# Two-block tower on one core: heads of a pair in one product each, gathers spread over the pairs

## The diff under test

Latents: one product of both sequences (256 columns) for the query latents and one for the key latents, in a bank each; so for queries, keys and values, with one copy out for both. They stand between the expert products. The second transpose to the recurrence, the taps and their products come later in the next pair's turn. Gathers are issued one or two sequences at a time in the turns of the pairs -1 to 3, and domains are routed pair by pair (the conversion on GpSimd); GpSimd's program is written out for all pairs.

```diff
-            def gather(pair):
-                for b in (2 * pair, 2 * pair + 1):
-                    for dst, table in ((hidden[:, b, :], emb_table), (dom_i[:, b:b + 1], domain_map)):
...
+            def gather(b):
+                for dst, table in ((hidden[:, b, :], emb_table), (dom_i[:, b:b + 1], domain_map)):
+                    pool.indirect_dma_start(
+                        out=dst, out_offset=None, in_=table,
+                        in_offset=bass.IndirectOffsetOnAxis(ap=ids_sb[:, b:b + 1], axis=0)
+                    ).then_inc(gathered[b // 2 % 3], 16)
+            AMID, BEHIND = {-1: (2, 3), 0: (4, 5), 1: (8,), 2: (11,), 3: (14,)}, {
+                0: (6, 7), 1: (9, 10), 2: (12, 13), 3: (15,)}
...
                 if front:
-                    if isinstance(i, int):
-                        pool.wait_ge(gathered[i + 1], 64)
+                    pool.wait_ge(gathered[(i + 1) % 3], 64 * ((i + 1) // 3 + 1))
                     for u in (0, 1):
                         wait(pool, baseT_done, fbefore)
                         pool.tensor_copy(x_tok[:, u, :], seq(hidden, i + 1, u)).then_inc(base_copied, 1)
-                if not back:
-                    gather(1)
+                    wait(pool, routed_set, i + 1)
+                    pool.tensor_copy(dom_f[:], dom_i[:, 2 * i + 2:2 * i + 4]).then_inc(domains_copied, 1)
                 if rec:
+                    rstd_of(2, 1, before)
                     convolved(i, 1, 0, 2)
-                if first:
-                    gather(2)
+                gather_amid(i)
                 if front:
                     rstd_of(0, 0, fn[0])
                     rstd_of(0, 1, fn[1])
-                if first:
-                    gather(3)
                 if back:
                     rstd_of(1, 0, n[0])
-                if first:
-                    gather(4)
-                if back:
+                    gather_behind(i, 0)
                     rstd_of(1, 1, n[1])
-                    if first:
-                        gather(5)
+                    gather_behind(i, 1)
                     rstd_of(2, 0, n[0])
-                    if first:
-                        gather(6)
...
-                    rstd_of(2, 1, n[1])
-                if first:
-                    gather(7)
-                    pool.wait_ge(gathered[2], 64 * (PAIRS - 2))
-            over_pairs(pool, body)
+            for i in range(-1, PAIRS):
+                body(i, front=i < PAIRS - 1, back=i >= 0, rec=i > 0)
... TensorE
+                def heads(x, w, done):
+                    pe.wait_ge(lat_ready, fn[x])
                     for c in range(KD):
-                        last = mm(pfront[u][:, c * T:(c + 1) * T], w[:, c * 128:(c + 1) * 128], x,
-                                  start=True, stop=True)
-                    last.then_inc(done, 1)
+                        last = mm(pfront[x][:, 2 * c * T:2 * (c + 1) * T], w[:, c * 128:(c + 1) * 128],
+                                  latT[:, x].rearrange("p u t -> p (u t)"), start=True, stop=True)
+                    last.then_inc(done, 2)
+                def compress(x, w):
+                    pe.wait_ge(nT_ready, fn[1])
+                    for k in range(KD):
+                        last = mm(pfront[x][:, 0:2 * T], w[:, k, :], nT[:, :, k, :],
+                                  start=(k == 0), stop=(k == KD - 1))
...
-                        transposes(pfront[u], x_tok[:, u, :]).then_inc(baseT_done, 1)
+                        transposes(pfront[1][:, u * D:(u + 1) * D], x_tok[:, u, :]).then_inc(baseT_done, 1)
                 if back:
                     scores(0, range(QUARTERS))
...
+                if rec:
+                    recurrence_transposed(1, behind=1)
                 if front:
                     expand(0)
                 if rec:
-                    recurrence_inputs()
+                    ranks_behind()
+                if front:
+                    expand(1)
                 if back:
                     scores(1, (0, 1))
-                if front:
-                    expand(1)
                 if back:
                     scores(1, (2, 3))
-                    if rec:
-                        delta(0, 2, 1, pback[1])
                     probs_transposed(0, 0)
+                if rec:
+                    inputs_behind()
                 if front:
                     masked_transposed(0)
                 if back:
                     probs_transposed(0, 1)
                 if front:
                     masked_transposed(1)
+                if rec:
+                    delta(0, 2, 1, pback[1])
...
                 if front:
-                    compress(0)
+                    compress(0, wdq_sb)
+                    compress(1, wdkv_sb)
...
                     experts(0, 2)
+                if front:
+                    heads(0, wuqT_sb, q_done)
+                if back:
                     gate_transposed(0)
                     gate_input(1)
                     experts(0, 3)
                     expert_bias(0)
+                if front:
+                    heads(1, keff_sb, k_done)
+                if back:
                     gate(1)
...
                 if front:
-                    compress(1)
-                    heads(0, lat_ready, wuqT_sb, latT[:, 0, 0, :], q_done)
-                    heads(1, lat_ready, wuqT_sb, latT[:, 1, 0, :], q_done)
-                    heads(0, q_ready, keff_sb, latT[:, 0, 1, :], k_done)
-                    heads(1, q_ready, keff_sb, latT[:, 1, 1, :], k_done)
-                    values(0)
-                if back:
+                    values()
+                if last_pair:
                     recurrence_transposed(1)
-                if front:
-                    values(1)
... ScalarE: queries() for both ahead of gate_transposed(0), keys() for both ahead of gate(1)
... VectorE
+                if front:
+                    route()
+                if back:
+                    maxima(0, range(QUARTERS))
                 if rec:
                     convolved(0, 0, 2, 1, conv_dve, TAPS * i - TAPS)
-                if back:
-                    maxima(0, range(QUARTERS))
                 if front:
                     expanded(0)
-                if rec:
-                    projected(0, 2, 1)
-                if back:
-                    weights(0)
+                if back:
                     maxima(1, (0, 1))
                 if front:
                     expanded(1)
                 if back:
                     maxima(1, (2, 3))
+                    probs_out(0, 0)
+                    if rec:
+                        projected(0, 2, 1)
+                    probs_out(0, 1)
                     if rec:
                         deltas(0, 2, 1, pback[1])
-                    for g in range(3):
-                        probs_out(0, g)
+                    weights(0)
+                    probs_out(0, 2)
                     weights(1)
...
                     attention_out(0)
                     weights(5)
+                    weights(6)
                     ln_apply(1, 0, n[0], seq(hidden, i, 0), n2_tok[:, 0, :])
-                    weights(6)
...
                     weights(8)
+                    weights(9)
                     ln_apply(1, 1, n[1], seq(hidden, i, 1), n2_tok[:, 1, :])
...
                     mix(1)
+                    if front:
+                        values()
...
-                if front:
-                    values(0)
-                    values(1)
-                if back:
-                    weights(9)
```

More of the change, by code:

```diff
@@ L92, in tower @@
         dom_i = sb("dom_i", [T, SEQS], I32)
-        dom_f = sb("dom_f", [T, SEQS])
+        dom_f = sb("dom_f", [T, 2])
         dom_no = sb("dom_no", [T, DOMAINS])
-        routed = sb("routed", [T, SEQS, DOMAINS])
+        routed = sb("routed", [T, 2, DOMAINS])
         ident = sb("ident", [128, 128])
@@ L225, in tower @@
         dve_set = sem("dve_set")
-        route_step = sem("route_step")
+        domains_copied, routed_set = sem("domains_copied"), sem("routed_set")
         prep_pe = sem("prep_pe")
@@ L247, in tower @@
         yT_ready, yT_back = sem("yT_ready"), sem("yT_back")
-        y_done, y_rsum, y_scaled, h2_done = sem("y_done"), sem("y_rsum"), sem("y_scaled"), sem("h2_done")
+        y_done, y_step, h2_done = sem("y_done"), sem("y_step"), sem("h2_done")
         xn2T_done, n2T_ready = sem("xn2T_done"), sem("n2T_ready")
@@ L401, in _, with gather_amid, gather_behind @@
         def _(pool):
-            def gather(pair):
-                for b in (2 * pair, 2 * pair + 1):
-                    for dst, table in ((hidden[:, b, :], emb_table), (dom_i[:, b:b + 1], domain_map)):
[L407 to L410, removed]
+            def gather(b):
[6 more added lines that the diff above has]
+                0: (6, 7), 1: (9, 10), 2: (12, 13), 3: (15,)}
+            def gather_amid(i):
+                for b in AMID.get(i, ()):
+                    gather(b)
+            def gather_behind(i, u):
```

(151 more changed lines are left out.)

12 lines of the change are left out of this document (removed).

## What the kernel has to compute

```python
h = emb[ids];  dom = domain_map[ids]                       # gathers by token id
for d in range(8): h += 0.1 * ((h0 @ W_exp[d].T) @ W_proj[d].T) * (dom == d)
n = layernorm(h)                                           # latent attention, 16 heads, causal
k_eff = (W_dq.T @ W_uq.T @ W_uk).reshape(16, 16, 128);  c_kv = n @ W_dkv.T
q = n @ W_dq.T @ W_uq.T
h += softmax((q . k_eff) @ c_kv.T / sqrt(16)) @ c_kv @ v_eff
n = layernorm(h)                                           # 8 experts, all computed
g = softmax(n @ gate_w + gate_b);  g = normalised(g * (g >= 0.1))
h += sum_e g[:, e] * (n @ expert_w[e] + expert_b[e])
x = layernorm(h)                                           # recurrence over 128 steps
p = (x + conv4(x)) @ in_w.T + in_b;  d = tanh(x @ dt_w.T + dt_b) @ tr_w.T
state = silu(d[t] + state) + p[t];  h += states @ out_w.T + out_b
x = layernorm(h)                                           # gated FFN on values rounded to fp4
h += linear4(silu(linear4(x, w_gate)) * linear4(x, w_up), w_down)
```

## Where the time went without the edit

| | |
|---|---|
| median of 3 runs | 624.18 us (622.8 to 624.62) |
| profiled execution | 621.62 us, span 619.6 us |
| PE busy | 539.5 us (87%) |
| PE weight loads | 324.9 us (52%) |
| VectorE (DVE) busy | 449.4 us (73%) |
| ScalarE (ACT) busy | 256.9 us (41%) |
| GpSimd (POOL) busy | 209.0 us (34%) |
| chain that ended last | PE 47%, DVE 13%, issue 11%, POOL 10%, ACT 10%, SPq 4% |

### One profiled run, no edit

One profiled execution on the slowest core, in us unless ns is written; L12 is line 12 of the kernel. 1 busy time (PEld: TensorE's weight loads), 2 busy tenths in 40 slices (PEclk: granted clock), 3 DMA queues, 4 the chain that ended last, 5 costly groups with the idle time before them and its releaser, 6 DMA issues.

```text
span 619.6 us, 9430 instructions
## 1 busy us (share of the span) xinstructions
PE 539.5 (87%) x3047; PEld 324.9 (52%) x3062; DVE 449.4 (73%) x1128; ACT 256.9 (41%) x797; POOL 209.0 (34%) x413
## 2 busy tenths in 40 slices
PE   2788969999998998998998998996279999999994
PEld 2555546555555555645645644652035655655653
DVE  1364757778778788787788778467568989889763
ACT  1363136236327326416515613821334555554431
POOL 6406561131213204114114114012226666664411
PEclk9997969999999999999999999997578999999997
DMA  6801100000000000000000000001400000000000
GB/s 184 263 3 35 35 17 1 2 0 0 0 0 0 0 0 0 0 0 0 0 0 0 0 0 1 2 2 36 91 9 0 19 17 10 17 16 12 19 17 17
DMA packets 13517, 12.75 MB, mean 21 GB/s; under 512 B 2795, under 2 KB 12724, under 8 KB 13492
## 3 DMA queue, kind: packets, MB, share of 16 engines
q1 hardware_dynamic: 12212, 10.34, 6.3%
q0 software_dynamic: 1280, 2.11, 1.2%
HBM read 8.25 MB, written 2.10 MB: 17 GB/s over the span
## 4 chain that ended last, share of the span: by engine, by line
PE 47%; DVE 13%; issue 11%; POOL 10%; ACT 10%; SPq 4%; DMA 2%; another core or an unknown queue 1%; DVEq 0%; POOLq 0%; ACTq 0%
PE psum L670 13%; ACT probs L1020 5%; PE psum L932 4%; SPq L391 3%; PE psum L610 3%; PE psum L962 3%; PE psum L588 3%; PE psum L763 3%; POOL hq L506 2%; DVE neg_max L1344 2%; POOL rstd L436 2%; POOL u_now L525 2%; PE psum L732 2%; POOL rstd L433 2%; DVE stats L1321 2%
## 5 line engine op out<-in xcount | busy, mean ns | idle before, releaser
L670 PE MATMUL psum<-expw_sb,n2T 128*128 128x512 f32 x256 | 119.3, 610 | 0.0
L433 POOL TENSOR_TENSOR rstd<-meanvar,ln_eps_col 128x1 f32<-128x1 f32 x64 | 17.7, 277 | 289.1 <-DVE meanvar L1325 288.9
L932 PE MATMUL psum<-wguT,n2T 128*128 128x512 f32 (+1 forms) x192 | 83.4, 586 | 0.0
L1020 ACT ACTIVATE probs<-psum,neg_max 128x128 f32<-128x128 f32 x256 | 69.1, 391 | 31.5 <-DVE neg_max L1344 31.3
L670 PEld LDWEIGHTS psum<-expw_sb,n2T 128*128 128x128 f32 x256 | 47.3, 195 | 47.7 <-issue 47.7
L932 PEld LDWEIGHTS psum<-wguT,n2T 128*128 128x128 f32 x192 | 38.3, 201 | 39.9 <-issue 34.7
L988 ACT ACTIVATE probsT<-psum 128x512 f32<-128x512 f32 (+2 forms) x88 | 39.7, 463 | 44.5 <-PE psum L624 26.0
L1344 DVE TENSOR_REDUCE neg_max<-psum 128x4 f32<-128x512 f32 x64 | 40.4, 682 | 18.4 <-PE psum L614 9.6
L962 PE MATMUL psum<-wdT,probsT 128*128 128x256 f32 x192 | 50.4, 406 | 0.1
L1406 DVE SCALAR_TENSOR_TENSOR acc<-psum,g_w,acc 128x256 f32<-128x256 f32 x96 | 42.1, 480 | 7.9 <-PE psum L670 2.0
L1164 ACT ACTIVATE probs<-u_now 64x16 f32<-64x16 f32 x128 | 27.3, 214 | 45.6 <-POOL u_now L525 29.8
(11 more groups left out here) (172 smaller groups left out, 1016.8 us busy)
## 6 DMA issues: line engine op xcount, KB each, us to landing
expw_sb<-in_expert_w SPq DMA_DIRECT2D x8, 256.0 KB
expw_sb<-hidden SPq DMA_DIRECT2D x16, 128.0 KB
result<-res SPq DMA_DIRECT2D x16, 128.0 KB
w_raw<-in_w_down SPq DMA_DIRECT2D x1, 704.0 KB
w_raw<-in_w_gate SPq DMA_DIRECT2D x1, 640.0 KB
w_raw<-in_w_up SPq DMA_DIRECT2D x1, 640.0 KB
wexp_sb<-in_w_expand SPq DMA_DIRECT2D x1, 256.0 KB
wproj_sb<-in_w_project SPq DMA_DIRECT2D x1, 256.0 KB
```

Of the source, the lines that this page charges most:

```text
L670: last = mm(pq[:, g, :], n2T[:, u, k, :], expw_sb[:, k, EPQ * g:EPQ * (g + 1), :].rearrange("p e n -> p (e n)"), start=(k == 0), stop=(k = ...
L932: last = mm(pgu[u][:, c0:c1], xqT[:, u, k, :], wguT[:, k, c0:c1], start=(k == 0), stop=(k == KD - 1))
L1020: last = nc.scalar.activation(probs[:, u, h, :], pq[:, g, j * T:(j + 1) * T], ACT.Exp, bias=neg_max[:, u, h:h + 1])
```

## Forecast, written ahead of the run

TensorE was taken to bound the loop of pairs, with a serial stretch at each change of pair. About 8 us over seven changes and 12 us in the first pair, together 20 us, gave 604 us, range 595 to 613.

## On the chip

Faster: a run takes 3.4% less time than it did.

The kernel takes 600.72 us, the median of 4 runs (599.54 to 605.41), against 624.29 us before in the same series: ratio 0.9663, 95% interval 0.9619 to 0.9706. The profiled execution took 600.67 us, its span is 598.7 us against 619.6 us.

The account below looks back on a forecast made before the run.

Parts of the forecast that it names:

- The first pair: Pair 0: gathers spread into idle GpSimd time remove stalls and lowered clock; 12 us counted beyond the loop's share.
- 2.1 of stall and 3 of clock: First pair, four gathers between two inverse deviations on GpSimd: 2.1 us of TensorE stall, about 3 us of lowered clock behind.
- 5.4 of wait and 3 of clock: End of first pair: 5.4 us of TensorE's long wait until the last gather lands, then 3 us of lowered clock.
- The change of pair: Last expert bias to first exponentials: 10.1 us before, some 5.5 us after, 4.5 us won before some comes back.
- The reason given: At the pair change: latents and heads move between expert products, second recurrence transpose and taps behind the scores; 4.5 us won.
- What the experts' stage gives back: Latents and heads, about 3 us, between experts, gaps hiding perhaps 1; projection store and first weight step ahead of residual add, 1.2.
- The loop's net: Pair-change gain less what comes back: about 1.2 us a pair, 8 us over seven changes.
- the sum: Whole kernel: 8 us over seven pair changes and 12 us in the first pair, together 20 us.
- The strongest way to slower: Products and VectorE steps delay the expert stage, 3 us a pair against the first pair's 12; near 633 us; slower 0.02.

## Afterwards

### Why the prediction was right, and which of its steps were not

The main cause of the gain is where the gathers stand in GpSimd's program. With the gathers alone moved into GpSimd's idle stretch, all else as before, the kernel took 609.05 us against 620.65, and its first two pairs 12.7 us less; with them alone put back into the new kernel it took 616.52 us, and its first pair 12.6 us more. The spans of these runs differ from those of the two kernels by 13.2 us (619.6 to 606.4) and 14.3 us (598.7 to 613.0, where two later pairs took 1.2 and 1.4 us longer). So 12.6 to 14.3 of the 20.9 us by which the span fell are theirs, and the other 6.6 to 8.3 come from the new order at the change of pair, net of the small losses below. A pair counts here from its first exponentials to those of the next; pair 0 is the first.

What the gathers did in the kernel before, in GpSimd's timeline:

```profile
47.86 1.02 POOL L407 DMA_INDIRECT hidden<-in_emb_table,ids_sb  x1 [0.17 <-issue]
...
51.93 0.95 POOL L407 DMA_INDIRECT dom_i<-in_domain_map,ids_sb  x1 [0.30 <-issue]
52.91 0.20 POOL L433 TENSOR_TENSOR rstd<-meanvar,ln_eps_col 128x1 f32<-128x1 f32 x1
```

And in the chain that ended last:

```profile
52.33 2.08 issue
...
56.72 8.08 PE psum L670 x12
...
68.13 5.25 PE psum L670 x12
...
83.39 2.33 DMA dom_i<-in_domain_map,ids_sb
```

- *The first pair, forecast at 12 us beside its share of the loop's gain: right, and sized well.* GpSimd issued four gathers, 1.25 us each, between the first layernorm's inverse deviations and the second's, so the second layernorm came late and PE stood for 2.1 us; the first twelve expert products behind that took 8.08 us, where the same twelve of the second sequence took 5.25. Four more gathers held the next pair's tokens until the last landed. After both stalls PE's granted clock fell, to 0.55 and 0.70 in the windows behind them; its two levels are 1.2 and 2.4 GHz. With the gathers alone moved the clock stays at 1.00 there, pair 0 goes from 58.27 to 47.35 us and pair 1 from 50.57 to 48.75: 12.7 us. Of these, 6.0 lie ahead of pair 0's last expert bias (forecast as 2.1 of stall and 3 of clock), 4.9 between that bias and the next exponentials and 1.8 in pair 1 (forecast as 5.4 of wait and 3 of clock). The Trainium skill, "TensorE: Matmul & The Clock Gate", section "What's actually happening", says that the array's clock is gated by how busy PE has been recently; the windows agree, 0.55 and 0.70 behind the stalls and 1.00 once they are gone. The clock is not a fixed part of the price: with the gathers put back into the new kernel PE was busy for 3.66 of 5 us at the first stall, where it had been 2.26, and the clock stayed at 1.00 behind it.

- *The change of pair, forecast to win 4.5 us: 5.2 us.* From the end of the last expert bias to the first exponentials it was 10.06 us and is 4.84 us. The reason given (front products out of the serial stretch, taps behind the maxima) holds, but the two moves depend on each other, which the prediction didn't see. With the products of queries and keys alone put back behind the experts the stretch takes 6.89 us, and a pair just 0.6 us more. With the taps alone put back ahead of the maxima the stretch takes 8.55 us, but a pair 6.8 us more, and the kernel 647.32 us: nothing is left for PE to do while the taps run, it stands idle for 3.77 us, and the clock falls to 0.58. The prediction priced the taps as time on VectorE and left out what an idle PE does to its own clock. It also left out a weight step of 0.96 us that VectorE ran ahead of the taps in the kernel before (at 185.80) and that the change moved into the experts' stage.

- *What the experts' stage gives back, forecast at about 2 us of products and 1.2 us of VectorE steps: 3.8 us, of other sizes.* From the end of the exponentials to the last bias it was 29.28 us (151.05 to 180.33) and is 33.07 us (135.59 to 168.66). The projection store, the steps of the recurrence's input and the weight step ahead of the residual add cost 1.6 us (it stood 3.75 us after the exponentials, now 5.32). The products cost less than was said: latents and queries hide in waits, and the key product alone shows, with 1.06 us of the 1.2 between the two biases. The rest, 1.0 us, was not forecast at all: two weight steps on VectorE (128x704), moved ahead of the second layernorm, run beside GpSimd's inverse deviations and stretch them. The power on 128x1 takes 1.24 us for the second sequence and 0.84 for the first, where it took 0.55 before. With the step beside the second alone moved later the power takes 0.57 us and a pair 0.6 us less; the step beside the first was not moved in any run, so its 0.3 us is read from the trace alone. The Trainium skill, "GPSIMD Engine Reference", section "Specifications", says that GpSimd's SBUF interfaces are shared with VectorE and contend with its instructions that have two SBUF inputs or run in a two-port mode; the row of the second sequence, beside a step with two SBUF operands, agrees. The step beside the first has one, and no trace here shows the mode it ran in.

- *The loop's net, forecast at 1.2 us a pair: 1.28 us a pair over pairs 2 to 6.* Right as a sum, by terms that missed on both sides, so that its closeness is in part luck.

- *Two small losses were not in the sum.* Pair 0 begins 1.24 us later: in the start-up the latents' products of both sequences take 3.51 us in the chain where the separate ones took 1.79, at a granted clock of 0.83 between 20 and 30 us, which was 1.00 there before. From pair 7 on 1.22 us are lost; what loses them stays open.

- *The strongest way to slower, the experts' stage delayed by more than the pair change gives,* came within 1.3 us a pair of being so (5.2 won, 3.8 given back, 0.3 lost among the exponentials), but never outweighed the first pair.

### What to carry to other kernels

An instruction that issues a gather occupies its engine's program like any other: count where in that program it stands, put it where the engine waits anyway, and don't stack issues between two steps of a latency chain. A move that shortens a serial stretch of PE should be checked for what PE does in the time that is left: if the next engine in line still takes as long, PE idles, and the clock that follows can cost nearly as much again as the wait. And a filler step on VectorE put beside a small GpSimd operation on the critical path isn't free, even when VectorE itself has the time.

### What the runs showed of the hardware that was not expected

- With the taps ahead of the maxima in the new kernel, PE was idle for 3.77 us at each change of pair; the granted clock was 0.58 over the 10 us from 190, in which the idle stretch ends, and the loss was nearly twice the late start (6.8 us a pair in all, 3.7 of it the late start). Gathers put back into the first pair gave the same picture once: an idle end of the pair, then scores in 2.02 us instead of 1.17.
- GpSimd's operations on 128x1 took 0.19 us and 0.55 us alone, and 0.78 us and 1.24 us beside VectorE's 128x704 steps with two SBUF operands (0.89 us each). Beside its 128x704 steps with one SBUF operand (0.53 us each) they took 0.42 and 0.84 us.
